# TensorE's loops written out, and two products of an attention stage moved within the quad

## The edit

TensorE's program has no loop left: each stage's quads 0 to 7 are written out by the new `written_out`, and the masked stage's ten steps by a plain Python loop, so that every quad's number is a constant in it. The other engines keep their loops. In the four attention stages the output's product moves from (2, 1) to (2, 2), and the values' product from (3, 1) to (3, 2); VectorE's reads of them move from ahead of `divide` to behind it in the same step.

```diff
 def slots(p):
-    return dict(t=(0, 2), q=(1, 1), k=(1, 2), o=(2, 1), v=(3, 1))
+    return dict(t=(0, 2), q=(1, 1), k=(1, 2), o=(2, 2), v=(3, 2))
...
+        def written_out(body):
+            for g in range(QUADS):
+                body(g, g % 2, g < QUADS - 1, g > 0)
...
-                        if behind and at["o"] == (u, 1):
-                            end_begin(g - 1)
-                        if more and at["v"] == (u, 1):
-                            values(g + 1)
                         take(picks, n)
                         if u:
                             divide(g, par, u - 1)
                         elif behind:
                             divide(g - 1, 1 - par, U - 1)
+                        if behind and at["o"] == (u, 2):
+                            end_begin(g - 1)
+                        if more and at["v"] == (u, 2):
+                            values(g + 1)
...
-                each_of_masked(pe, body)
+                for g in range(QUADS + 2):
+                    body(g, g % 2)
...
-                over_parities(pe, body)
+                written_out(body)
...
-                    over_parities(pe, experts0)
+                    written_out(experts0)
...
-                    over_parities(pe, routed)
+                    written_out(routed)
```

## The computation

```python
def _layernorm(x): return (x - mean(x)) / sqrt(var(x) + 1e-5)      # per token

x = x + xattn0(_layernorm(x), ctx)        # 16 heads of 8, softmax            stage L0x
x = x + attention(layernorm(x) * ln1_w)   # causal, 16 heads of 8             stage L0s
x = x + moe_mlp(layernorm(x) * ln2_w)     # 8 experts, top 2, gelu            stage L0m
x = x + relu_xattn1(_layernorm(x), ctx)   # relu on q, k, v and the output    stage L1x
x = x + routed_mlp(_layernorm(x))         # shared + 16 experts of capacity   stages L1a, L1b
x = x + xattn2(_layernorm(x), ctx)        #                                   stage L2x
x = x + int8_linear(_layernorm(x))        # with stage L3
x = x + masked_xattn3(_layernorm(x), ctx) # 8 heads, softmax kept to a top 32 of given weights, layernorm
x = x + linear3(_layernorm(x))            #                                   stage L3

# each xattn: q, k, v = proj(...); softmax(q k^T / sqrt(8)) v; times Wo, plus bo
```

## Where the time went without the edit

| | us |
|---|---|
| time, median of 3 runs (lowest, highest) | 2015.66 (2006.96, 2015.70) |
| profiled execution, its own time | 2008.02 |
| its span | 2006.2 |
| TensorE matmul busy | 1636.4 (82%) |
| TensorE weight load busy | 1141.6 (57%) |
| VectorE busy | 1281.2 (64%) |
| ScalarE busy | 747.4 (37%) |
| GpSimd busy | 535.8 (27%) |
| granted TensorE clock, mean | 0.864 |

### One profiled run, no edit

How to read it: one execution, slowest core, us unless ns; L and a number is a source line. 1 busy time by engine, 2 the same in 40 slices (tenths; PEclk the granted TensorE clock), 3 DMA queues, 4 the chain that set the end, 5 groups by cost and what they waited for, 6 DMA issues and landing times. The chain is left out here.

```text
span 2006.2 us, 59690 instructions
## 1 busy us (share of the span) xinstructions
PE 1636.4 (82%) x22633; PEld 1141.6 (57%) x22633; DVE 1281.2 (64%) x5688; ACT 747.4 (37%) x1177; POOL 535.8 (27%) x704
## 2 busy tenths in 40 slices
PE   4988958989997999887898766669638889589995
PEld 2666634545555666664666544447416666467774
DVE  2545536876777999983545554559826666658763
ACT  2433422332233666563434321224214334245441
POOL 2111013212100333233221034410245541324433
PEclk9878968988898999996989866779858789789997
DMA  7200000000000000000000000035400000000000
GB/s 213 62 3 3 3 1 2 15 9 8 9 15 11 20 21 20 20 16 28 3 2 3 2 21 27 16 98 150 116 23 24 15 9 3 2 2 8 13 13 17
DMA packets 66745, 52.37 MB, mean 26 GB/s; under 512 B 6603, under 2 KB 59243, under 8 KB 66339
## 3 DMA queue, kind: packets, MB, share of 16 engines
q1 hardware_dynamic: 61219, 41.27, 7.3%
q0 software_dynamic: 4096, 6.86, 1.2%
q10 hardware_dynamic: 1152, 0.39, 0.1%
HBM read 33.26 MB, written 16.78 MB: 25 GB/s over the span
## 5 line engine op out<-in xcount | busy, mean ns | idle before, releaser
L1192 DVE TENSOR_REDUCE nm<-ps 128x8 f32<-128x616 f32 (+1 forms) x256 | 231.0, 902 | 293.7 <-PE ps L1884 286.9
L878 ACT ACTIVATE pt<-ps 77x2048 f32<-77x2048 f32 (+1 forms) x128 | 239.9, 1874 | 277.1 <-PE ps L1906 277.1
L1884 PE MATMUL ps<-arena 32*128 32x308 f32 (+1 forms) x1024 | 248.2, 564 | 46.0 <-DVE nm L1192 26.1
L1903 PE MATMUL ps<-arena 32*77 32x128 f32 (+1 forms) x4096 | 205.8, 320 | 16.8 <-ACT mT L791 16.8
L1485 DVE MATCH_REPLACE8 arena<-top,arena 128x77 f32<-128x77 f32 x1024 | 214.9, 224 | 0.0
L1903 PEld LDWEIGHTS ps<-arena 32*77 32x77 f32 (+1 forms) x4096 | 148.3, 177 | 68.7 <-issue 33.5
L1487 DVE MAX8 top<-arena 128x8 f32<-128x77 f32 x1024 | 156.9, 225 | 0.1
L1208 DVE RECIPROCAL rcd<-ps 128x128 f32<-128x128 f32 x128 | 122.2, 955 | 52.9 <-PE ps L1920 50.6
L1920 PEld LDWEIGHTS ps<-pt,arena 77*32 77x32 f32 (+1 forms) x4096 | 107.9, 113 | 74.7 <-issue 73.7
L1920 PE MATMUL ps<-pt,arena 77*32 77x128 f32 (+1 forms) x4096 | 143.9, 283 | 6.9 <-DVE arena L1212 6.9
L1884 PEld LDWEIGHTS ps<-arena 32*128 32x128 f32 x1024 | 87.6, 208 | 107.2 <-issue 94.6
(11 more groups left out here) (268 smaller groups left out, 3166.1 us busy)
## 6 DMA issues: line engine op xcount, KB each, us to landing
arena<-aw_in SPq DMA_DIRECT2D x32, 308.0 KB, 2.8
to_experts<-zrow SPq DMA_DIRECT2D x1, 5120.0 KB, 26.2
arena<-to_experts SPq DMA_DIRECT2D x16, 320.0 KB, 3.1
of_experts<-arena SPq DMA_DIRECT2D x16, 320.0 KB, 2.7
arena<-ctx_in SPq DMA_DIRECT2D x2, 1232.0 KB
x_out<-x SPq DMA_DIRECT2D x8, 256.0 KB, 2.4
arena<-w_gate_in SPq DMA_DIRECT2D x16, 88.0 KB, 2.1
arena<-w_up_in SPq DMA_DIRECT2D x16, 88.0 KB, 2.1
```

Of the source, the lines that this page charges most:

```text
L878: act.activation(pt2[0:keys, u % 2, :], ps[0:keys, 0:GROUPS, :].rearrange("k b n -> k (b n)"), ACT.Exp, scale=8.0 ** -0.5).then_inc(exp_do ...
L1192: dve.tensor_reduce(nm[:, u, half * 2 * PER:(half + 1) * 2 * PER].rearrange("q (b h) -> q b h", b=2), ps[:, GROUPS:GROUPS + 2, 0:PER * key ...
L1884: last = pe.matmul(ps[:, GROUPS + b, 0:PER * keys], qt[par][rows(j), u * S:(u + 1) * S], of_keys(par)[rows(j), u].rearrange("c i k -> c (i ...
L1903: pe.matmul(ps[0:keys, j, i * S:(i + 1) * S], of_keys(par)[rows(j), u, i, :], qt[par][rows(j), u * S:(u + 1) * S], start=not own, stop=False)
```

## Forecast, written ahead of the run

TensorE was taken to set the pace in the four projecting attention stages. Straight code's -62 us and the moved products' +8 us summed to -54 us from 2015.7, about 1962 us, with 8 chances in 10 for 1932 to 1996 us.

## Measured

The edit cost 3.2% of the run time.

| | before | after |
|---|---|---|
| time, median (lowest, highest), us | 2015.68 (2006.96, 2018.31) | 2078.49 (2071.26, 2088.78) |
| ratio to before (95% interval) | | 1.032 (1.027 to 1.038) |
| profiled execution, its span, us | 2008.02, 2006.2 | 2071.26, 2069.5 |
| mean granted TensorE clock | 0.864 | 0.825 |
| time at 1.2 GHz, 2 x span x (1 - clock), us | 546 | 724 |

A forecast was written before the change was run, and what follows sets the result against it.

The forecast's parts named there:

- The jumps: TensorE's loops, mainly in four attention stages: each jump costs 3.3 us idle, up to 8.5 us clock; straight code saves 62 us.
- The wait for the keys: TensorE waits 31.0 us in 24 places for ScalarE's scaled keys; with the output's product moved, the wait stays, renamed.
- The moved products' price: Values' product no longer fills the maxima copy's 0.44 us: 11 us lost over 28 quads, less 3 us from VectorE.
- The other side: Other engines' jumps hold the quad, clock falls as before, two uncovered copies per quad cost 25 us: 2040 us; slower 0.05.

## Review

### Why the prediction was wrong

The change has two parts with opposite effects. TensorE's straight code won 65 us: alone it took 1951.17 us against 2016.17. Moving the two products on top of it cost 127 us, which made 2078.49 us.

The main cause of the measured outcome is TensorE's clock. The two moved products leave a wait of 1.48 us at place (2, 1) of each quad with nothing but the transposed scores behind it; in three of the five quads looked at in stage L0x the clock fell there from 2.4 to 1.2 GHz and stayed down for some 34 to 37 us, so that a quad of some 510 matmuls takes 40 us and not 25. The profiled executions spent 724 us at 1.2 GHz with the change and 472 us with the straight code alone. Two runs show that this is the cause: with ScalarE's eviction of the keys split in two, so that the wait was 0.48 us, the kernel took 1899.25 us in place of 2078.49; and with the wait kept, but four products of 128 x 128 put behind it, 1978.28 us, in spite of 35 us of added work.

The prediction had four parts.

- The jumps. It said that each costs about 3.3 us of idleness and up to 8.5 us of clock, and gave straight code 62 us: 7 for each of eight jumps in the attention stages, 6 for the rest. The sum was right: the waits behind those jumps (26.0 us) are gone, and straight code alone won 65 us. By stages it was less even than forecast, and that part of the agreement is luck: the four attention stages won 23, 12, 7 and 11 us, 53 of the 56 forecast; the masked stage won 6, and the two expert stages lost about 3 together. The Trainium skill says in "Runtime: NRT & Kernel Launch", section "Instruction fetch mechanics", that a taken branch to a target outside the instructions already fetched stalls the engine until they are fetched. The trace agrees as far as the idle time goes, with 3.44 us at one jump and no such wait there once the code is straight; the fetch itself is in no row.
- The wait for the keys. It said that TensorE's wait for ScalarE's keys would stay and only change its name. Right: the output's product waited 1.32 us for the keys before, and the transposed scores now wait 1.48 us for the maxima's copy, which ScalarE makes behind the same keys.
- The moved products' price: "28 quads x about 0.4 us = 11 us lost, less VectorE dividing one step sooner, 3 us", 8 us in all. This is the step that failed. On straight code the moves cost 2078.49 - 1951.17 = 127 us, and on loops 2111.64 - 2016.17 = 95 us. Even the part that was priced, the time of a quad at 2.4 GHz, came to more: 25.4 against 24.7 us, 0.7 x 28 = 20 us. The other some 107 us fit the clock, of which the term had none: 252 us more at 1.2 GHz cost at most half of that, 126 us.
- The other side. It held that the time could end higher if the other engines' jumps held the quad back, at 2040 us, and gave slower a chance of 0.05. The way that came about was another: it was not that the gain of the jumps stayed away, but that the moves cost twice as much as it.

The prediction had the means to ask. It charged 8.5 us of clock to a pause of 3.44 us, and then kept a pause of 1.3 us while taking away the product that stood behind it, and gave the clock nothing for that. What the rows of before could not tell is the size: there, at that place, with the output's product behind the wait, falls were short. With straight code and the old places the quads of L0x took 24.6 to 26.3 us, at a clock of 0.94 to 1.00.

The moves also work on each other. With straight code, the output's product alone moved cost 45 us (1995.93 us): the clock fell in most quads of L0x and was back after 14 us. The values' product alone moved cost 27 us (1978.15 us) by the medians, with mostly 3 us falls. Together they cost 127, as the stretch at 1.2 GHz grew to some 34 to 37 us.

The self-attention stage escaped: the moves cost it nothing (339 us with them, 341 us without, at a clock of 0.92 and 0.91). It has the same wait at (2, 1), 1.39 us, but behind it come four matmuls with 128 x 128 weights and 512 columns for its causal mask, 1.04 us. That is the pattern of the run with four products put behind the wait, without any added work. It fits the cause and does not prove it, as no run took the mask's matmuls away.

The Trainium skill tells of such falls in "TensorE: Matmul & The Clock Gate", section "HAM oscillation — how this bites in real kernels": in its example a DMA wait of about 3 to 5 us between bursts of matmuls brings the clock down, and the next burst starts at half of it. The trace agrees that a wait between matmuls can be followed by a fall, but here one of 1.48 us was enough (at 106.54 us), and how long the clock stayed low depended on the order of the work around it.

What stays open: whether it is the kind of the products behind the wait (128 x 128 weights against tiles of 32 x 77), or that there was more work there, or that the added 1.1 us shifted the waits in time. The added products changed all three. Nor does every wait of 1.48 us end in a fall: the quad from 73.2 to 98.6 us has one, at a clock of 1.00 throughout. Why some escape, no run here shows.

### What to carry to other kernels

A small piece of work that stands behind a wait of TensorE may be worth far more than its own length, where the clock falls and returns within a stage as here: price a move of such a piece by the granted clock of the quads, not by idle microseconds alone. Change one thing at a time, as here straight code won 65 us and a move that came with it lost 127. And look at the order of the engine that is waited for: ScalarE's copy of 0.29 us stood behind 2.1 us of evictions that were needed only later in the quad, and splitting those gave 179 us over the changed kernel.

### What the runs showed of the hardware

A wait of 1.48 us, not only the 3.44 us of a jump, was followed by a fall of the clock to 1.2 GHz. How long it stayed there varied with the order of the same matmuls: about 3, 14 or 34 to 37 us in quads of L0x. In the self-attention stage a wait of 1.39 us with 128 x 128 matmuls behind it went with a stage clock of 0.92. A jump in TensorE's loop left it idle for up to 3.4 us with nothing to wait for, and the straight program brought no new wait of that kind in the attention stages.
